# A two-layer attention and expert kernel on eight cores: last quarter by blocks of 128 tokens, wider mask products, new orders

## The chip, the cores and the metric

The kernel runs on the 8 cores of one Trainium2 chip, one launch, each core on its own sequence of 512 tokens with the same weights. The time is that of the slowest core in device microseconds. Nothing is exchanged between the cores.

## What is computed

Two layers, each `x = x + attention(layernorm(x)) * silu(ffn(layernorm(x)))`. Per core x is 512 x 128, with 16 heads of 8 columns.

```python
xn = layernorm(x)                          # layer 0
s  = softmax(causal(rope(q) @ rope(k).T / sqrt(8))) @ v @ Wo.T
g  = silu(xn + expert_w[argmax(xn @ gate_w.T)] @ xn)        # 8 experts, one chosen
x  = x + s * g
xn = layernorm(x)                          # layer 1
s  = softmax(q @ k.T / sqrt(8) + slope * (key - query)) @ v @ Wo.T + bo   # q, k, v with biases
g  = silu(sum over the top 2 of 8 experts of share * relu(xn @ W1[e]) @ W2[e])
x  = x + s * g
```

Layer 0 is causal, so its first half of the tokens needs scores with keys 0 to 255 only. Layer 1 looks at all 512 keys.

## The kernel before

**Staging.** The tokens of a core are 4 blocks of 128. A step works on a half (t = 0 or 1: two blocks, 256 tokens), and the 16 heads are 4 groups (g) of 4 members (m). A layer is, by half: layer norm (`ln`, `xn`), transposition (`xnT`, L773), projections (`proj`, L786), the gate and v products (`gate`, `v`, L795), and `sel`, which spreads a group's heads over the partitions (L814 and L815) and is copied out by ScalarE or VectorE (L979 to L997 and L1199, L1201). Part of the spread keys goes by DMA from `k_rows` to `k_heads` (`kz`, L740). By group and half then: scores `s` (L838), whose row maximum VectorE takes (`row_max`, L1224, L1232, L1235), the maximum's transport to the query rows (`mx` on GpSimd L1327, L1329; `mT` L846 and L1240), the transposed scores `st` (L854) with ScalarE's exponential into `probs` (L1029), the causal mask on GpSimd (L1336, layer 0), the product with v `pv` (L872), its copy `oc` (L1038), and the transposition and division `oT` (L881, L1255, L1257). Per half at the end: `onT` (L889) transposes the heads' output, ScalarE copies it to `o_heads` (L1048), `wo` (L898) is the output product, `gated` (L1282) multiplies it by the gating, `res` (L1291) adds the residual, and SyncE stores (L755). Beside it run the experts: `y0` in layer 0 (L914), and in layer 1 `h` (L928), ScalarE's relu (L1056) and `y1` (L937). Each needs the tokens multiplied by an expert's weight. `xe` does this on GpSimd (L1343) from a row that a DMA spreads, and for four experts of layer 1's first half `near` does it on TensorE and VectorE (L920, L1248). The weights come from the gate chain: 5 small VectorE operations in layer 0 and 16 in layer 1 (L1092 to L1127), then a transposition (`ohT`, L803).

**What sets the order.** Every engine runs one list, which a planner in the file makes before the kernel is built: a list scheduler with a cost in microseconds for each step, PSUM banks by kind (7 in all, 2 for `s`) and a rank for each step from the table `RANK`. The order is fixed then. A step that is not ready holds up everything behind it on its engine. Where the planner sees TensorE idle for over 0.321 us it puts in products that nobody reads (`warm`, L776, 384 bf16 columns into the bank `warm_ps`): 38 of them.

**First scores of layer 0.** For t = 0 a group has three score banks. The first holds four heads of block 0, 128 keys each. The second and third hold two heads each of block 1, 256 keys each. The causal mask is put in by TensorE: a product of a bf16 identity with `mask_b` (128 x 128) covers the diagonal blocks (L835), and the scores are added on it. In a bank of two heads it covers 2 x 128 columns, and the scores come in four products of 128 keys, two of which start their own columns:

```python
return [(m, 1, HCOLS * (m % 2) + P * n, slice(P * n, P * n + P), n == 1) for m in (2 * j - 2, 2 * j - 1) for n in range(2)]
```

**End of layer 1.** `onT` for t = 1 is two transposes into one bank, one copy of 256 columns, two `wo` products into one bank, `gated` and `res` over 256 columns each, and one store of 128 x 256 (128 KB).

## Time and profile before

| | us |
|---|---|
| median of 3 runs (lowest, highest) | 168.28 (167.65, 169.2) |
| the profiled execution, its time | 167.66 |
| its span, slowest core (core 2) | 165.9 |
| spans of the 8 cores | 164.7 to 165.9 |
| TensorE busy, VectorE busy, ScalarE busy in the span | 156.8, 117.6, 104.6 |

The time of an execution is 1.8 us more than its span, which runs from the first to the last instruction of the core. TensorE matmuls overlap, so that its busy time is an upper bound. In the chain of waits each piece is the time by which it moved the end, and that is the better cost of a product: a step of `h`, `y0`, `y1` or `proj` is two records of one fp32 product.

### The profile page before, as it was taken

Reading aid. Unit: us, or ns where it says so; the run is one execution under the profiler, and the core shown is the slowest. Engines: PE = TensorE matmul, PEld = TensorE weight load, DVE = VectorE, ACT = ScalarE, POOL = GpSimd, SP = SyncE. Lnnn points to the kernel's source line nnn. Section 1 sums busy time; section 2 is a strip of 40 time slices with the busy share of each in tenths; the row PEclk is TensorE's granted clock in tenths of the full one; section 3 lists DMA queues with packets and bytes.
Section 4 is the critical chain, followed back from the end, with each engine's and each line's share of the span. In section 5 each row is a group of like instructions: output and inputs, shape, how many; then the busy total and the mean of one; then the engine's idle time right before and its main releaser. Section 6 shows DMA issues by size and latency. Waiting matters only on the chain.

```text
span 165.9 us, 4078 instructions; the slowest of 8 cores (164.7 to 165.9 us)
## 1 busy us (share of the span) xinstructions
PE 156.8 (95%) x1266; PEld 126.1 (76%) x1266; DVE 117.6 (71%) x317; ACT 104.6 (63%) x240; POOL 48.4 (29%) x96
## 2 busy tenths in 40 slices
PE   6589999999999999999988999999999999999992
PEld 3358779887979977768856898877887788789751
DVE  6689567788898985858398988791999089562143
ACT  3955795582649375973583394937882597379830
POOL 7470004359993332201150067000000000001150
PEclk9999999999999999999999999999999999999998
DMA  5882143464009400013512570000000000000001
GB/s 113 216 288 40 30 91 94 102 203 144 6 0 304 205 0 4 2 21 76 122 36 48 117 142 0 0 4 0 0 4 4 0 0 4 0 4 0 0 4 63
DMA packets 7388, 10.33 MB, mean 62 GB/s; under 512 B 900, under 2 KB 6404, under 8 KB 7112
## 3 DMA queue, kind: packets, MB, share of 16 engines
q1 hardware_dynamic: 7216, 9.93, 22.6%
q8 instruction: 12, 0.20, 0.5%
q10 hardware_dynamic: 152, 0.14, 0.5%
q14 instruction: 8, 0.07, 0.2%
HBM read 8.36 MB, written 0.29 MB: 52 GB/s over the span
## 4 chain that ended last, share of the span: by engine, by line
PE 84%; DVE 7%; DMA 2%; issue 2%; ACT 2%; POOL 1%; DVEq 0%; ACTq 0%; POOLq 0%
PE bank L838 16%; PE bank L854 15%; PE bank L872 14%; PE bank L937 8%; PE bank L928 7%; PE bank L914 4%; PE bank L814 2%; DMA x_in<-in_x 2%; PE warm_ps L776 2%; PE bank L881 2%; PE bank L786 2%; PE bank L846 2%; ACT probs L1029 2%; PE bank L835 1%; PE bank L815 1%
## 5 line engine op out<-in xcount | busy, mean ns | idle before, releaser
L1029 ACT ACTIVATE probs<-bank 128x512 f32<-128x512 f32 (+1 forms) x112 | 56.2, 573 | 16.6 <-PE bank L854 11.8
L1235 DVE TENSOR_REDUCE row_max<-bank 128x1 f32<-128x512 f32 x64 | 42.3, 688 | 15.1 <-PE bank L838 14.6
L838 PE MATMUL bank<-k_heads,q_rows 128*128 128x512 f32 (+2 forms) x144 | 52.6, 416 | 0.0
L854 PE MATMUL bank<-q_maxed,k_heads 128*128 128x256 f32 x224 | 41.2, 294 | 0.0
L854 PEld LDWEIGHTS bank<-q_maxed,k_heads 128*128 128x128 f32 x224 | 35.5, 189 | 3.9 <-issue 0.6
L838 PEld LDWEIGHTS bank<-k_heads,q_rows 128*128 128x128 f32 x144 | 24.5, 191 | 2.7 <-issue 1.0
L872 PE MATMUL bank<-probs,v_ext 128*32 128x256 f32 (+1 forms) x448 | 25.1, 366 | 0.3 <-DVE row_max L1235 0.2
L1327 POOL CAST max_part<-row_max 128x8 fp32r<-128x8 f32 x16 | 3.2, 199 | 74.5 <-DVE row_max L1235 53.1
L1056 ACT ACTIVATE hid<-bank 128x256 f32<-128x256 f32 x32 | 12.3, 387 | 15.1 <-PE bank L928 12.6
L1343 POOL TENSOR_TENSOR spread<-xnT,spread 128x256 f32<-128x256 f32 x28 | 20.0, 744 | 6.1 <-DMA spread<-expert_rows 5.1
L872 PEld LDWEIGHTS bank<-probs,v_ext 128*32 128x32 f32 x448 | 14.3, 109 | 9.4 <-issue 2.2
L1232 DVE CUSTOM_DVE_ANT_0 bank<-bank,in_second_s 128x512 f32<-128x512 f32 (+1 forms) x32 | 19.5, 644 | 2.0 <-PE bank L838 1.6
L937 PE MATMUL bank<-hid,in_w_s 128*128 128x256 f32 x64 | 18.6, 382 | 0.0
L928 PE MATMUL bank<-spread,in_w_s 128*128 128x256 f32 x64 | 18.3, 380 | 0.0
L1336 POOL TENSOR_SCALAR_AFFINE_SELECT probs<-probs 128x512 f32<-128x512 f32 x16 | 10.0, 642 | 12.3 <-ACT probs L1029 12.3
L1038 ACT COPY o_sb<-bank 128x256 f32<-128x256 f32 x16 | 6.0, 375 | 10.8 <-PE bank L872 10.8
L928 PEld LDWEIGHTS bank<-spread,in_w_s 128*128 128x128 f32 x64 | 11.6, 190 | 1.5
L937 PEld LDWEIGHTS bank<-hid,in_w_s 128*128 128x128 f32 x64 | 10.8, 189 | 0.9
L1224 DVE TENSOR_REDUCE row_max<-bank 128x2 f32<-128x512 f32 (+1 forms) x12 | 8.2, 688 | 4.4 <-PE bank L838 4.4
L776 PE MATMUL warm_ps<-warm_in 128*128 128x384 bf16 x38 | 9.0, 377 | 1.3 <-DVE warm_in L1073 1.3
L914 PE MATMUL bank<-spread,in_expert_s 128*128 128x256 f32 x32 | 9.8, 387 | 0.0
L1240 DVE TENSOR_TENSOR q_maxed<-bank,q_rows 128x256 fp32r<-128x256 f32 x16 | 6.7, 419 | 2.6 <-PE bank L846 2.6
(131 smaller groups left out, 197.7 us busy)
## 6 DMA issues: line engine op xcount, KB each, us to landing
spread<-expert_rows SPq DMA_DIRECT2D x28, 128.0 KB, 4.3
in_w_s<-in_w SPq DMA_DIRECT2D x2, 1024.0 KB, 8.3
k_heads<-k_rows SPq DMA_DIRECT2D x8, 96.0 KB
in_second_s<-in_second SPq DMA_DIRECT2D x1, 645.5 KB, 9.1
in_rope_s<-in_rope SPq DMA_DIRECT2D x1, 512.0 KB, 6.6
in_expert_s<-in_expert SPq DMA_DIRECT2D x1, 512.0 KB, 9.8
k_heads<-k_rows SPq DMA_DIRECT2D x4, 72.0 KB
in_rows_s<-in_rows SPq DMA_DIRECT2D x1, 258.5 KB, 7.1
```

What stands on the lines that cost most here:

```text
L776: pe.matmul(warm_ps[:, 0:WARM_COLUMNS], warm_in[:, 0:P], warm_in[:, 0:WARM_COLUMNS], start=True, stop=True)
L838: mm = pe.matmul(bank[:, c:c + keys.stop - keys.start], q_rows[:, g, P * qb:P * qb + P], k_heads[:, g, m, keys], start=not over_mask, stop ...
L854: mm = pe.matmul(bank[:, c:c + queries(t, q0)], k_heads[:, g, m, P * kb:P * kb + P], q_maxed[:, g, q0:HCOLS * (t + 1)], start=True, stop=True)
L872: mm = pe.matmul(bank[ROWS * m:ROWS * m + ROWS, HCOLS - n:HCOLS], v_ext[l][:, kb, MEMBERS * g + m, :], probs_of(l, g, t)[:, i, m, c:c + n] ...
L914: pe.matmul(bank[:, 0:HCOLS], col["expert0"][:, D * e:D * e + D], spread[e][:, cols_of(t)], start=e == 0, stop=e == E - 1)\
L928: pe.matmul(bank[:, 0:HCOLS], col["w1"][:, c], spread[e][:, cols_of(t)], start=True, stop=True).then_inc(full, 1)
L937: pe.matmul(bank[:, 0:HCOLS], col["w2"][:, c], hid_of(t, e, f)[:], start=first, stop=last).then_inc(y1_step.sem, 1)
L1029: nc.scalar.activation(probs_of(l, g, t)[:, i, m, 0:n], W.bank(step)[:, 0:n], ACT.Exp, scale=1.0 / SQRT_DK)\
L1056: nc.scalar.activation(hid_of(t, e, f)[:], W.bank(step)[:, 0:HCOLS], ACT.Relu).then_inc(W.free_sem(step), 1)
L1232: ins = dve.tensor_tensor_reduce(out=scores, in0=scores, in1=col["causal"][:, SEQ - n:SEQ], scale=1.0, scalar=LOWEST, op0=ALU.add, op1=ALU ...
L1235: ins = dve.tensor_reduce(most, scores, AX.X, ALU.max)
L1343: nc.gpsimd.tensor_tensor(spread[e][:, c], xnT[l][:, c], spread[e][:, c], ALU.mult).then_inc(xe_done.sem, 1)
```

## The change

Four parts.

1. In the two-head banks of layer 0's first half the mask product now covers the whole bank: `mask_b` is 128 x 256 with zeros in the first half, the mask product has 512 columns, and the scores are two products of 256 keys.
2. The last half of layer 1 (l = 1, t = 1) goes by blocks from `onT` to the store. Block 2 takes the bank `warm_ps`, block 3 the old bank, with five new semaphores. ScalarE copies twice 128 columns, VectorE has four operations of 128 columns in place of two of 256, and SyncE stores two times 128 x 128. No `warm` product is put in from that `onT` on.
3. The planner's costs are changed in small ways (loads, masks, the first products of a step).
4. All 50-odd ranks are new, and with them the order on every engine. 31 `warm` products are left of 38.

```diff
-    return [(m, 1, HCOLS * (m % 2) + P * n, slice(P * n, P * n + P), n == 1) for m in (2 * j - 2, 2 * j - 1) for n in range(2)]
+    return [(m, 1, HCOLS * (m % 2), slice(0, HCOLS), True) for m in (2 * j - 2, 2 * j - 1)]
...
+def by_blocks(l, t):
+    return (l, t) == (1, 1)
...
-    "k": (1557.48, -5367.67), "mT": (-1510.39, -569.57), "layer": -2520.49, "chain": (-5289.95, -1143.06),
+    "k": (2426.04, -5827.15), "mT": (-2052.71, -1025.61), "layer": -5096.63, "chain": (-5495.96, 104.37),
...
-        while start - at > WARM_GAP:
+        while start - at > WARM_GAP and ("onT", 1, 1) not in (s for _, s in filled):
...
-        mask_b, ident_b = sb("mask_b", [P, P], BF16), sb("ident_b", [P, P], BF16)
+        mask_b, ident_b = sb("mask_b", [P, HCOLS], BF16), sb("ident_b", [P, P], BF16)
...
-            for h in HALVES:
-                b = blocks_of(h)
-                sp.wait_ge(*sum_done.at(("res", 1, h)))
-                sp.dma_start(out[:, b], x_out[:, b]).then_inc(out_stored, 16)
-            sp.wait_ge(out_stored, 16 * len(HALVES))
+            sp.wait_ge(*sum_done.at(("res", 1, 0)))
+            sp.dma_start(out[:, blocks_of(0)], x_out[:, blocks_of(0)]).then_inc(out_stored, 16)
+            sp.wait_ge(first_out, 1)
+            sp.dma_start(out[:, HALF:HALF + 1], x_out[:, HALF:HALF + 1]).then_inc(out_stored, 16)
+            sp.wait_ge(*sum_done.at(("res", 1, 1)))
+            sp.dma_start(out[:, HALF + 1:], x_out[:, HALF + 1:]).then_inc(out_stored, 16)
+            sp.wait_ge(out_stored, 16 * 3)
...
-                        n = sum(masked for _, _, _, _, masked in parts)
-                        under = bank[:].rearrange("p (m k) -> p m k", m=n)[:, :, SEQ // n - P:]
-                        pe.matmul(under, ident_b[:], mask_b[:].unsqueeze(1).to_broadcast([P, n, P]), start=True, stop=False,
-                                  skip_group_check=True)
+                        n = len(parts)
+                        k = SEQ // n
+                        pe.matmul(bank[:].rearrange("p (m k) -> p m k", m=n), ident_b[:], mask_b[:, HCOLS - k:].unsqueeze(1).to_broadcast([P, n, k]),
+                                  start=True, stop=False, skip_group_check=True)
...
                     for n in range(HALF):
-                        mm = pe.transpose(bank[:, P * n:P * n + P], o_norm[:, HALF * t + n, :], ident[:])
+                        into = warm_ps if by_blocks(l, t) and n == 0 else bank
+                        mm = pe.transpose(into[:, P * n:P * n + P], o_norm[:, HALF * t + n, :], ident[:])
+                        if into is warm_ps:
+                            mm.then_inc(first_turned, 1)
...
+                        if by_blocks(l, t) and n:
+                            pe.wait_ge(*W.emptied(("onT", l, t)))
+                        into = warm_ps if by_blocks(l, t) and n == 0 else bank
+                        mm = pe.matmul(into[:, D * n:D * n + D], o_heads[:, P * k:P * k + P], col[f"wo{l}"], start=True, stop=True)
+                        if into is warm_ps:
+                            mm.then_inc(first_wo, 1)
...
+                    if by_blocks(l, step[2]):
+                        first, rest = slice(c.start, c.start + P), slice(c.start + P, c.stop)
+                        act.wait_ge(first_turned, 1)
+                        nc.scalar.activation(o_heads[:, first], warm_ps[:, 0:P], ACT.Identity, bias=col["bv"]).then_inc(first_heads, 1)
+                        act.wait_ge(*W.filled(step))
+                        nc.scalar.activation(o_heads[:, rest], W.bank(step)[:, P:2 * P], ACT.Identity, bias=col["bv"]).then_inc(W.free_sem(step), 1)
+                        continue
...
+                        dve.wait_ge(first_wo, 1)
+                        dve.tensor_tensor(gated[:, first], warm_ps[:, 0:D], g_tok[l][:, first], ALU.mult).then_inc(first_gated, 1)
+                        dve.wait_ge(*W.filled(("wo", l, t)))
+                        dve.tensor_tensor(gated[:, last], W.bank(("wo", l, t))[:, D:2 * D], g_tok[l][:, last], ALU.mult)\
+                           .then_inc(W.free_sem(("wo", l, t)), 1)
+                        dve.wait_ge(*bias_step.at(("bias", 1, t)))
+                        dve.wait_ge(first_gated, 1)
+                        dve.tensor_tensor(x_out[:, first], gated[:, first], x_res[:, first], ALU.add).then_inc(first_out, 1)
+                        continue
```

TensorE at the first two-head score bank of layer 0, before:

```order
25 L835 MATMUL bank<-mask_b,ident_b 128x512
26 L838 MATMUL bank<-k_heads,q_rows 128x128 x4
27 L803 MATMUL bank<-ident,weight 8x128 x4
28 L835 MATMUL bank<-mask_b,ident_b 128x2x128
29 L838 MATMUL bank<-k_heads,q_rows 128x128 x4
```

And after, with what now stands ahead of the first bank (L824 and L825 are `sel`, L845 the mask, L848 the scores):

```order
22 L824 MATMUL bank<-k_hi,pick 128x256
23 L825 MATMUL bank<-k_lo,pick 128x256
24 L824 MATMUL bank<-k_hi,pick 128x256
25 L825 MATMUL bank<-k_lo,pick 128x256
26 L824 MATMUL bank<-k_hi,pick 128x256
27 L825 MATMUL bank<-k_lo,pick 128x256
28 L824 MATMUL bank<-k_hi,pick 128x256
29 L825 MATMUL bank<-k_lo,pick 128x256
30 L845 MATMUL bank<-mask_b,ident_b 128x512
31 L848 MATMUL bank<-k_heads,q_rows 128x128 x4
32 L813 MATMUL bank<-ident,weight 8x128 x2
33 L845 MATMUL bank<-mask_b,ident_b 128x512
34 L848 MATMUL bank<-k_heads,q_rows 128x256 x2
```

The four key pieces of the second half stand ahead of the first scores; before, two of them did (and two came after the second bank). The two-head bank has three products in place of five.

TensorE where layer 0's last scores are done, before (L872 is `pv`, L846 `mT`, L854 `st`, L914 `y0`):

```order
200 L838 MATMUL bank<-k_heads,q_rows 128x384
201 L854 MATMUL bank<-q_maxed,k_heads 128x256
202 L854 MATMUL bank<-q_maxed,k_heads 128x128
203 L854 MATMUL bank<-q_maxed,k_heads 128x256
204 L854 MATMUL bank<-q_maxed,k_heads 128x128
205 L854 MATMUL bank<-q_maxed,k_heads 128x256
206 L854 MATMUL bank<-q_maxed,k_heads 128x128
207 L914 MATMUL bank<-spread,in_expert_s 128x256
208 L872 MATMUL bank<-probs,v_ext 32x256 x12
209 L872 MATMUL bank<-probs,v_ext 32x128 x4
```

After (L848 `s`, L935 `y0`, L882 `pv`, L856 `mT`, L864 `st`):

```order
194 L848 MATMUL bank<-k_heads,q_rows 128x384
195 L935 MATMUL bank<-spread,in_expert_s 128x256 x2
196 L882 MATMUL bank<-probs,v_ext 32x256 x12
197 L882 MATMUL bank<-probs,v_ext 32x128 x4
198 L882 MATMUL bank<-probs,v_ext 32x256 x12
199 L882 MATMUL bank<-probs,v_ext 32x128 x4
200 L856 MATMUL bank<-identr,max_part 128x128 x2
201 L864 MATMUL bank<-q_maxed,k_heads 128x256 x3
202 L864 MATMUL bank<-q_maxed,k_heads 128x128
```

Five `st` of group 2, which stood ahead of the run of `pv`, now stand behind it, and the `pv` of group 0 has moved from 30 rows earlier into the run.

VectorE in the last quarter of layer 1, after (L1312 and L1314 are `gated`, L1318 and L1331 `res`); before, these were two rows, L1282 and L1291, of 128x256:

```order
245 L1312 TENSOR_TENSOR in_expert_s<-warm_ps,xnT 128x128
246 L1314 TENSOR_TENSOR in_expert_s<-bank,xnT 128x128
247 L1318 TENSOR_TENSOR x_in<-in_expert_s 128x128
248 L1331 TENSOR_TENSOR x_in<-in_expert_s 128x128
```

The residual of the first block stands between the gating and the residual of the second.

## Rows read from the trace of the kernel before

**Rows 1.** The page: busy by engine, and the group of exponentials (L1029).

```profile
PE 156.8 (95%) x1266; PEld 126.1 (76%) x1266; DVE 117.6 (71%) x317; ACT 104.6 (63%) x240; POOL 48.4 (29%) x96
...
L1029 ACT ACTIVATE probs<-bank 128x512 f32<-128x512 f32 (+1 forms) x112 | 56.2, 573 | 16.6 <-PE bank L854 11.8
```

**Rows 2.** Windows: length, busy of PE, PEld, DVE, ACT, POOL, granted clock, DMA.

```profile
55.00:60.00 5.00, 5.00 (x36) 4.72 (x34) 4.88 (x16) 2.77 (x6) 0.41 (x1) 1.00 0.20 82
...
80.00:85.00 5.00, 4.20 (x28) 3.39 (x27) 3.13 (x10) 3.02 (x10) 1.85 (x3) 1.00 0.47 106
85.00:90.00 5.00, 4.32 (x21) 3.32 (x21) 4.32 (x15) 2.51 (x7) 1.03 (x2) 1.00 0.29 61
```

**Rows 3.** The chain, 17 to 32 us: start, us, what.

```profile
17.59 0.38 PE bank L835
...
20.58 0.32 PE bank L814 x2
20.90 0.12 PE bank L815 x2
21.02 1.08 PE warm_ps L776 x6
...
25.73 0.23 PE bank L835
...
26.36 0.12 PE bank L835
26.49 0.40 PE bank L838 x4
...
31.19 0.29 PE bank L838
```

**Rows 4.** Timeline, ScalarE and VectorE, 20 to 24 us; in brackets the idle time before.

```profile
20.30 1.49 ACT L997 CAST k_heads<-bank 24x256 fp32r<-24x256 f32 x4
...
23.28 0.69 DVE L1224 TENSOR_REDUCE row_max<-bank 128x4 f32<-128x512 f32 x1 [1.22 <-PE bank L838]
```

**Rows 5.** The chain, 47 to 74 us.

```profile
47.81 1.65 PE bank L872 x32
...
69.54 0.65 POOL probs L1336
...
73.86 0.41 PE bank L889 x2
```

**Rows 6.** Timeline, 66 to 95 us.

```profile
66.12 3.35 ACT L1029 ACTIVATE probs<-bank 128x512 f32<-128x512 f32 x7
...
84.43 0.35 PE L814 MATMUL bank<-k_hi,pick 32*128 32x256 f32 x1 [0.80 <-ACT k_rows L988]
...
88.08 0.38 PE L803 MATMUL bank<-ident,weight 128*8 128x128 f32 x2 [0.68 <-DVE weight L1127]
...
89.59 5.33 DVE L1235 TENSOR_REDUCE row_max<-bank 128x1 f32<-128x512 f32 x8 [0.37 <-PE bank L838]
```

**Rows 7.** The chain, 83 to 97 us: in the gate chain, and products behind it.

```profile
83.86 0.42 DVE spread L1248
...
88.46 0.86 PE bank L937 x4
...
95.74 0.47 PE bank L854 x4
```

**Rows 8.** Timeline of the last quarter's ScalarE and VectorE.

```profile
161.41 0.48 ACT L1048 ACTIVATE o_heads<-bank,in_second_s 128x256 f32<-128x256 f32 x1 [1.19 <-PE bank L889]
...
162.76 0.42 DVE L1282 TENSOR_TENSOR in_expert_s<-bank,xnT 128x256 f32<-128x256 f32 x1 [0.58 <-PE bank L898]
163.29 0.42 DVE L1291 TENSOR_TENSOR x_in<-in_expert_s 128x256 f32<-128x256 f32 x1
```

**Rows 9.** The two stores: issue time in ns, and us from issue to landing.

```profile
L755 SPq DMA_DIRECT2D out<-x_in x2: 337/338/338, 162.2 to 163.7; - x2
...
out<-x_in SPq DMA_DIRECT2D x2, 128.0 KB, 1.7
```

35 lines of the change are left out of this document (22 added, 13 removed), and 9 rows, old and new, of the table RANK.

## The prediction

> **What bounds the kernel.** I read the page first. TensorE is busy 156.8 of 165.9 us, VectorE 117.6, ScalarE 104.6 [rows 1]. Busy matmuls overlap, so I went on to the chain of waits, where a piece's length is what it really cost. From 17.59 us, the first score bank, nearly every piece is TensorE, until two places: the end of layer 0, where the chain runs over ScalarE's exponentials and GpSimd's masks (66 to 70 us) [rows 5, 6], and the start of layer 1's second half, where it runs over VectorE's gate operations for 7 us (81 to 88 us). The windows show the second: TensorE is busy 4.20 and 4.32 of 5 us, against 5.00 before it [rows 2]. The timeline puts names to it: 0.80 us idle before a `sel` that waits for ScalarE, and 0.68 us before the transposition L803 that waits for the last gate operation [rows 6]. A smaller place is the head: TensorE runs six `warm` products at 21.02 us because it has nothing to do [rows 3]. So time goes down in three ways only: less work on TensorE in the full stretches, work pulled forward into those idle places, or a shorter tail behind the last product.
>
> **Part 1, the masks.** A two-head bank costs 0.12 (mask, 256 columns) + 0.40 (four scores) = 0.52 us [rows 3]. The new one has a mask of 512 columns, 0.23 us where it follows products of its own kind [rows 3], and two products of 256 columns. The trace has no score product of 256, but `st` is one of the same types and width: four take 0.47 us, 0.12 each [rows 7]. Sum 0.23 + 0.24 = 0.47, a saving of 0.05. There are 8 such banks. The two of group 0 lie in the waiting of the head, so 6 count: 0.3 us. The ends are 0 (all hidden) and 8 x 0.17 = 1.4 us (if the wider mask were free), and I stay by the rows.
>
> The old scores of 128 keys take 0.10 us each and 256 columns 0.12 [rows 3, 7], so width is nearly free here and the number of products is what costs. A rule speaks against the merge: the Trainium skill, "TensorE: Matmul & The Clock Gate", Back-to-back issue gap, gives an isolated gap of 134 cycles for 128 columns and 262 for 256, and at 2.4 GHz that is 56 and 109 ns, so merging four products would save nothing and the wider mask would be pure cost. As an estimate from that page a bank would go from 0.33 to 0.43 us, 0.8 us lost over eight. The same section's sustained 81 ns for pairs of weight load and product of 128 columns lies nearer the 0.10 of the trace. I go by the trace and keep the other as a rival.
>
> **Part 2, the head's order.** Now all four key pieces of the second half stand ahead of the first bank; two stood behind the second bank. Each `sel` is 0.22 us (0.32 + 0.12 for two [rows 3]), and the extra two go into the wait for the first bank, which I expect 0.15 later than 17.59. What matters is ScalarE: the placement of group 1's keys (four copies, 1.49 us from 20.30 [rows 4]) stood behind the copies of those two `sel`, and group 1's first bank waits for it and the `q` copy behind it. VectorE idles 1.22 us for that bank [rows 4]. Adding up ScalarE's copies in the new order brings that bank forward by 0.6 us, and the warm products ahead of it go from six to four. From there to the first scores of the second half (31.19 [rows 3]) the new list holds two `sel` (0.44) and one `st` (0.2) less, of which one `sel` and the `st` only come later, and the masks' 0.3. Sum 0.6 + 0.44 + 0.2 + 0.3 = 1.5. VectorE has nine maxima and three additions in that stretch and only its 1.22 of idle to give. I take **-1.2**, ends 0 and -1.9.
>
> **Part 3, the second half of layer 0.** The `pv` of group 0 (1.65 us at 47.81 [rows 5]) and five `st` (0.2 each) leave the stretch of scores and go behind it. TensorE has 2.6 us less to do there, but VectorE is busy 4.88 of 5 [rows 2], so that the last score comes about 1.0 earlier, not 2.6. Then the bill comes: ScalarE has 13 exponentials behind the run of eight `pv` instead of eight. Seven take 3.35 us, 0.48 each [rows 6]; 13 are 6.2, and with the copies between them (1.9) 8.1, from 4.9 us after the last score, since the copy of the run's result stands first. The last exponential ends at 58.3 + 4.9 + 8.1 = 71.3 without the head's gain, where it ended at 66.12 + 3.35 = 69.47 [rows 6]: 1.8 later. Two masks of 0.65 [rows 5] stand behind it as before. But the `near` products and an `sel` that stood behind now stand ahead of `onT`, so that `onT` (73.86 [rows 5]) is 0.4 later and the second half's gate product 0.3. I take **+0.3**, ends -1.0 and +1.8.
>
> **Part 4, the gate chain.** VectorE's `near` of expert 3 (0.42 in the chain at 83.86 [rows 7]) stood between the gate operations and now stands ahead of them: **-0.4**. Ends 0 and -0.4.
>
> **Part 5, work pulled into the idle place.** TensorE idled 0.80 + 0.68 us there [rows 6]. In the new list two more `y1` (0.43 each, from 0.86 for two [rows 7]) and two more `sel` (0.22 each) stand ahead of the transposition that ends the gate chain. They are gone from what follows: 0.86 + 0.44 = **-1.3**. What could eat it is VectorE: eight maxima take 5.33, 0.67 each [rows 6]. From 88 to 149 us it has 64 of them (43 us) and some 7 us of other work, and idles some 2.3 us in each of three runs of `pv`, since only two score banks are in flight: 57 of 61. It has room for 1.3, not for much more. Ends 0 and -1.8.
>
> **Part 6, the last quarter.** ScalarE's copy of 256 columns takes 0.48 and ends at 161.89 [rows 8]. With two copies of 128 the first starts one transposition earlier, and the second ends about when the old one did. Behind that copy stands one product instead of two, 0.2 less. VectorE had 0.42 + 0.42 and a gap of 0.11 between them [rows 8]; now gating, residual of block 2 and residual of block 3 of 128 columns follow (not in the trace: each between half of 0.42 and all of it, an estimate of 0.28, and 0.2 where one overlaps the next): 0.7 against 0.95. So the last sum is ready 0.45 earlier. SyncE however issues the store of block 2 first, 0.34 us [rows 9], and block 2's sum is ready only 0.2 ahead of block 3's, so that the last store starts 0.3 earlier. It moves 64 KB in place of 128. The transfer took 1.7 us from issue to landing [rows 9]; half the bytes are worth between 0 and 0.25. Sum **-0.4**, ends +0.3 (if three stores in flight get in each other's way) and -0.7. The warm products there ran beside ScalarE's copy and cost nothing.
>
> The Trainium skill, "DMA: Bandwidth & Descriptors", Anatomy of one DMA, has a fixed 2.0 us and the bytes at 436 GB/s, and as an estimate from it 64 KB less are worth 0.15 us; its rule to coalesce below 64 KB would speak for one store. Sum by it: the same to 0.1 us.
>
> **The sum.** -1.2 + 0.3 - 0.4 - 1.3 - 0.4 = -3.0 us. Against it stands what no row shows: every engine has a new list, and TensorE has no wait worth naming from 31 to 66 and from 88 to 155 us, so a new list can only lose there. I allow 1.0 us, a third of the gain; ends 0 and 3. Forecast -2.0 us on the profiled execution, 167.66 to 165.7. That execution lies 0.6 below the median of 168.28, so on the median it is **166.3 us**, 1.2% less. A measurement of this kernel tells about 1% from no change.
>
> **Rivals.**
> 1. *The other engines take it back.* In layer 0's second half VectorE is at 4.88 of 5, and in layer 1 at 57 of 61; a few waits of 0.2 to 0.4 us on score banks would use up parts 2, 4 and 5. Left are the masks and the tail, 0.3 + 0.4: 168.28 - 0.7 = 167.6. For it: the load just named. Against it: TensorE's work really falls, and VectorE had idle time in the head and in each `pv` run.
> 2. *The merged scores cost more than four small ones* (the page's rule above, as a mechanism: a product of 256 takes twice one of 128). At 0.12 for 256 columns and, were the small ones 0.06, the bank would lose 0.1 in place of saving 0.05: -2.0 + 0.3 + 0.8 = -0.9, 167.4. Against it: four took 0.40.
> 3. *Slower: ScalarE's pile at the end of layer 0.* If exponentials come not at the pitch of 0.48 but at the group's mean of 0.573 [rows 1] with waits between them, and the copies likewise, the 8.1 us become 9.6, the last one ends 3.3 later, and layer 1's scores, which need all keys, start that much later with nothing for TensorE to do. With two masks' 0.65 that is +3.9; the head (-1.2), the tail (-0.4) and half a us elsewhere remain, the work pulled forward is lost in the idle: +1.8, 170.1. It decides from the point where the last exponential of layer 0 ends after 73 us. Against it: seven of these ran at 0.48 in just this place.
>
> **Chances.** Forecast 0.46, rival 1 0.34, rival 2 0.06, rival 3 0.14. So faster by over 1% 0.46, within 1% 0.40, slower by over 1% 0.14. The range: the low end is the sum without the allowance and 0.4 more for the ends of the masks and stores, 168.28 - 3.4 = 164.9. At the high end it takes in rivals 1 and 2 and a small loss, 168.5, and leaves out rival 3 and little else.
>
> **What would show it.** Right: two-head banks of 0.47 in the chain, the first scores of the second half near 30.0, TensorE busy above 4.6 of 5 in the windows where it was 4.20 and 4.32, the first score of layer 1 about a us earlier, the last store issued 0.3 earlier relative to the last `oT`. Wrong: the chain running over VectorE or ScalarE between 31 and 60 or 95 and 150 us (rival 1), banks of over 0.52 (rival 2), the last exponential of layer 0 after 73 us and an idle TensorE behind it (rival 3).

## The result: no gain, 0.5% slower

The changed kernel takes 168.86 us (median; 167.49 to 171.11), the kernel before in the same session 167.63. The ratio is 1.0047, 95% interval 1.0024 to 1.0069. I had forecast 166.3 with a range of 164.9 to 168.5. The time lies just outside the range, and the direction is wrong. The forecast started from 168.28 for the kernel before, so that as a ratio it was 0.988, and the miss is 1.7%. Executions in which the cores of one die were over 1% longer at a lower clock are left out of the ratios and of all medians of core spans below.

The spans of all cores after the change show what the medians hide:

```profile
core: us from the first to the last instruction, mean granted TensorE clock
core 0: 166.4 us, clock 0.990
core 1: 164.3 us, clock 0.998
...
core 5: 163.9 us, clock 0.998
...
core 7: 167.3 us, clock 0.989
```

Before, the eight spans lay between 164.7 and 165.9. Now they lie between 163.9 and 167.3: the best core is 0.8 faster than the best before, the slowest 1.4 slower, and the time is that of the slowest. Over all executions the typical core has 165.0 us in both kernels, but the slowest core of an execution went from 165.7 to 166.9 (medians; the kernel before as timed beside the first four experiments).

The page of the slowest core (core 7), against [rows 1]:

```profile
PE 158.4 (95%) x1243; PEld 125.7 (75%) x1243; DVE 115.5 (69%) x319; ACT 103.4 (62%) x241; POOL 48.1 (29%) x96
...
PEclk9999999999779999999999999999999999999999
...
L935 PE MATMUL bank<-spread,in_expert_s 128*128 128x256 f32 x32 | 10.5, 422 | 1.9 <-POOL spread L1385 1.9
```

There are 23 TensorE products fewer (16 in the masks, 7 warm). The row of tenths has a place at 42 to 50 us where TensorE's granted clock is down, and one `y0` product (L935) waited 1.9 us for GpSimd. The chain of waits, against [rows 3, 5], says for what:

```profile
24.89 0.23 PE bank L845
25.12 0.23 PE bank L848 x2
...
25.80 0.46 ACT probs L1050
26.26 3.50 DMA expert_rows<-ohT
...
32.94 7.16 DMA spread<-expert_rows
40.24 0.58 POOL spread L1385
40.93 1.27 POOL spread L1385 x2
42.29 0.74 POOL spread L1385
43.17 0.67 PE bank L935 x2
```

The first two pieces are a two-head bank: 0.23 + 0.23 = 0.46 us, where 0.47 was forecast. Then the chain leaves TensorE for 17 us: the gate's rows are stored (3.50 us), issued by SyncE, and land 7.16 us after their issue. GpSimd multiplies, and only then does `y0` run. In the chain before, this stretch was TensorE's alone. The windows of the same core (columns as in [rows 2]) give the price:

```profile
35.00:40.00 5.00, 4.91 (x40) 3.78 (x39) 4.25 (x16) 1.09 (x3) 2.85 (x6) 1.00 0.77 145
40.00:45.00 5.00, 3.14 (x20) 2.83 (x19) 2.60 (x10) 2.88 (x8) 4.76 (x7) 0.93 0.62 119
45.00:50.00 5.00, 5.00 (x22) 4.35 (x22) 3.32 (x10) 1.01 (x4) 4.90 (x10) 0.73 0.01 2
```

TensorE loses 1.86 us in idle, and behind it the granted clock is 0.73 of full speed on average: it stood at the lower level, 1.2 GHz, from 44.3 to 47.7 us. That is half of 3.4 us of work, 1.7 us more.

A second loss is at the end. The timeline of SyncE's queue on a disturbed core (2) and on a clean one (5), each with its three stores:

```profile
160.46 0.34 SPq L761 DMA_DIRECT2D out<-x_in  x1
161.31 0.34 SPq L763 DMA_DIRECT2D out<-x_in  x1
161.69 2.05 SPq L765 DMA_DIRECT2D out<-x_in  x1
```

```profile
160.55 0.34 SPq L761 DMA_DIRECT2D out<-x_in  x1
161.40 0.34 SPq L763 DMA_DIRECT2D out<-x_in  x1
161.78 0.43 SPq L765 DMA_DIRECT2D out<-x_in  x1
```

From the last `onT` to the end it is 4.5 us on cores 1, 5 and 6 (4.9 to 5.1 before, so -0.4 as forecast), and 5.6 to 6.1 on the five others. The view of the DMA queues from 161 to 166 us says what differs. On core 2 there is a line that core 5 lacks:

```profile
DMA  0039950705820000000010000078100000000000
...
q1 hardware_dynamic: 432, 0.26, 17.2%
q8 instruction: 1, 0.02, 1.8%
...
out<-x_in SPq DMA_DIRECT2D x2, 64.0 KB, 3.2
```

A packet of 16 KB of program code runs among the stores (1.5 us long, from 161.9), the DMA engines stand idle for 1.6 us ahead of their last work, and the two stores of 64 KB land 3.2 us after their issue. On core 5 they take 1.6, and its piece of code had come at 159.0.

### The profile page after: what moved, and what is told of

It reads as the page before. It is cut to its first block, busy times and chain, and to the rows that moved or that the text cites. A ratio compares the mean times of both kernels' runs of the same rounds, so it can differ in the third digit from the quotient of the medians.

```text
span 167.3 us, 4038 instructions; the slowest of 8 cores (163.9 to 167.3 us)
## 1 busy us (share of the span) xinstructions
PE 158.4 (95%) x1243; PEld 125.7 (75%) x1243; DVE 115.5 (69%) x319; ACT 103.4 (62%) x241; POOL 48.1 (29%) x96
## 4 chain that ended last, share of the span: by engine, by line
PE 79%; DMA 8%; ACT 5%; issue 2%; SPq 2%; POOL 2%; DVE 1%; ACTq 0%; POOLq 0%; DVEq 0%
PE bank L848 14%; PE bank L864 14%; PE bank L882 12%; PE bank L949 8%; PE bank L958 8%; DMA spread<-expert_rows 4%; PE bank L935 4%; PE bank L796 4%; PE bank L824 2%; PE bank L805 2%; DMA expert_rows<-ohT 2%; SPq L759 2%; ACT k_heads L1024 2%; POOL spread L1385 2%; PE bank L891 2%
## 5 line engine op out<-in xcount | busy, mean ns | idle before, releaser
L1050 ACT ACTIVATE probs<-bank 128x512 f32<-128x512 f32 (+1 forms) x112 | 56.8, 575 | 23.1 <-PE bank L864 13.3
L848 PE MATMUL bank<-k_heads,q_rows 128*128 128x512 f32 (+3 forms) x128 | 52.9, 456 | 0.3 <-ACT k_heads L1018 0.3
L864 PE MATMUL bank<-q_maxed,k_heads 128*128 128x256 f32 x224 | 40.6, 291 | 0.0
L864 PEld LDWEIGHTS bank<-q_maxed,k_heads 128*128 128x128 f32 x224 | 35.4, 190 | 4.1 <-issue 1.1
L848 PEld LDWEIGHTS bank<-k_heads,q_rows 128*128 128x128 f32 x128 | 23.7, 194 | 4.9 <-issue 2.1
L882 PE MATMUL bank<-probs,v_ext 128*32 128x256 f32 (+1 forms) x448 | 25.0, 366 | 0.0
L882 PEld LDWEIGHTS bank<-probs,v_ext 128*32 128x32 f32 x448 | 14.3, 109 | 8.6 <-issue 1.8
L958 PE MATMUL bank<-hid,in_w_s 128*128 128x256 f32 x64 | 19.1, 384 | 0.0
L935 PE MATMUL bank<-spread,in_expert_s 128*128 128x256 f32 x32 | 10.5, 422 | 1.9 <-POOL spread L1385 1.9
L949 PEld LDWEIGHTS bank<-spread,in_w_s 128*128 128x128 f32 x64 | 10.9, 189 | 0.9
L786 PE MATMUL warm_ps<-warm_in 128*128 128x384 bf16 x31 | 8.4, 430 | 1.3 <-DVE warm_in L1101 1.3
L935 PEld LDWEIGHTS bank<-spread,in_expert_s 128*128 128x128 f32 x32 | 6.0, 207 | 2.7 <-issue 2.3
```

The lines of the kernel that those rows point to most:

```text
L848: mm = pe.matmul(bank[:, c:c + keys.stop - keys.start], q_rows[:, g, P * qb:P * qb + P], k_heads[:, g, m, keys], start=not over_mask, stop ...
L864: mm = pe.matmul(bank[:, c:c + queries(t, q0)], k_heads[:, g, m, P * kb:P * kb + P], q_maxed[:, g, q0:HCOLS * (t + 1)], start=True, stop=True)
L882: mm = pe.matmul(bank[ROWS * m:ROWS * m + ROWS, HCOLS - n:HCOLS], v_ext[l][:, kb, MEMBERS * g + m, :], probs_of(l, g, t)[:, i, m, c:c + n] ...
L935: pe.matmul(bank[:, 0:HCOLS], col["expert0"][:, D * e:D * e + D], spread[e][:, cols_of(t)], start=e == 0, stop=e == E - 1)\
L949: pe.matmul(bank[:, 0:HCOLS], col["w1"][:, c], spread[e][:, cols_of(t)], start=True, stop=True).then_inc(full, 1)
L958: pe.matmul(bank[:, 0:HCOLS], col["w2"][:, c], hid_of(t, e, f)[:], start=first, stop=last).then_inc(y1_step.sem, 1)
```

## The experiments

All are timed beside the kernel before, on the same chip as it. "Core" is the span of the typical core, "slowest" that of the slowest core, medians over a kernel's executions, in us. The experiments ran in five sessions on four chips, and the kernel before varied with them: slowest core 165.7 beside the runs named x, 165.9 beside y, 166.2 beside z and beside o, 166.7 beside p. So runs of two sessions are compared by their ratios. Theory A: the experts' rows of layer 0 come too late for the new orders. Theory C: three stores disturb each other. Theory F: the last piece of TensorE's code falls among the stores.

| run | ratio (95%) | core | slowest |
|---|---|---|---|
| the change | 1.0047 (1.0024 to 1.0069) | 165.0 | 166.9 |
| x3 new orders alone | 1.000 (0.998 to 1.002) | 164.7 | 165.8 |
| x4 masks and last quarter alone | 0.998 (0.996 to 1.000) | 164.1 | 165.2 |
| z3 masks alone | 1.001 (0.998 to 1.005) | 164.85 | 166.5 |
| x2 change, one last store | 1.001 (0.999 to 1.004) | 164.7 | 166.1 |
| x1 change, experts reordered | 1.015 (1.012 to 1.018) | 165.15 | 168.4 |
| y4 x2, maxima first | 0.998 (0.995 to 1.002) | 164.6 | 166.1 |
| y1 change, longer code | 0.999 (0.996 to 1.002) | 164.45 | 165.85 |
| z1 y1, both lists eased | 1.007 (1.004 to 1.010) | 164.5 | 167.0 |
| z2 x4, longer code | 0.997 (0.994 to 1.001) | 164.25 | 165.8 |
| y3 old kernel, no rows | 0.996 (0.992 to 0.999) | 165.0 | 165.5 |
| y2 new orders, no rows | 0.988 (0.980 to 0.996) | 163.5 | 163.9 |
| z5 y1, no rows | 0.981 (0.978 to 0.985) | 162.5 | 162.95 |
| p1 old kernel, bf16 rows | 0.995 (0.992 to 0.997) | 165.2 | 165.75 |
| p2 + new orders | 0.986 (0.983 to 0.990) | 163.8 | 164.4 |
| p3 + masks | 0.988 (0.984 to 0.992) | 163.9 | 164.8 |
| p4 change, bf16 rows | 0.987 (0.983 to 0.991) | 163.7 | 164.8 |
| o1 p4, longer code | **0.982 (0.979 to 0.985)** | 162.5 | 163.1 |
| o2 z2, bf16 rows | 0.989 (0.986 to 0.992) | 164.0 | 164.3 |

### First four: the parts apart, and two suspects

> The changed kernel's orders on all engines, with the masks and the last quarter of the kernel before. Prediction's terms: head -1.2, end of layer 0 +0.3, gate chain -0.4, work pulled forward -1.3, allowance +1.0, in all -1.6 us, ratio 0.990. Theory A: the head's 2.4 us are given back where the rows of the experts are late and at the end of layer 0, first score of layer 1 at 86.3 to 88.9 us as in the changed kernel: between -0.3 and +0.8 us, ratio 0.998 to 1.005.

> The kernel before with its own ranks, costs and orders, with the wider masks and the last quarter by blocks alone (no warm product behind the last onT). Prediction's terms: masks -0.3, last quarter -0.4, in all -0.7 us, ratio 0.996. Theory C (third store): masks -0.3, last quarter +0.5 to +1.2 on the cores where the third store is slow, so that the slowest core is 0.2 to 0.9 us later, ratio 1.001 to 1.005; two-head banks of 0.46 to 0.47 us in the chain.

The orders alone are worth nothing (forecast -1.6), the parts alone -0.4 us. So the change as a whole is worse than its two pieces added, which no term of mine allows for. Without the new orders the last piece of code came 0.8 to 1.0 us behind the last `onT` on seven cores (159.6 to 162.7 us), and they took 4.5 to 4.8 us from there to the end. In the orders alone the span of core 0 was 163.3 us, that of core 7 166.7: the spread of the cores comes with the orders.

```diff
-            sp.wait_ge(first_out, 1)
-            sp.dma_start(out[:, HALF:HALF + 1], x_out[:, HALF:HALF + 1]).then_inc(out_stored, 16)
-            sp.wait_ge(*sum_done.at(("res", 1, 1)))
-            sp.dma_start(out[:, HALF + 1:], x_out[:, HALF + 1:]).then_inc(out_stored, 16)
+            sp.wait_ge(first_out, 1)
+            sp.wait_ge(*sum_done.at(("res", 1, 1)))
+            sp.dma_start(out[:, blocks_of(1)], x_out[:, blocks_of(1)]).then_inc(out_stored, 16)
```

> The changed kernel with the last 256 tokens in one store of 128 KB behind both residuals; all else by blocks as changed. Theory C (three stores within 3 us get in each other's way): the issue of the last store is back at 0.34 to 0.45 us on all cores and its landing at 1.7 to 1.9; from the last onT to the end 4.6 to 4.8 us on every core (4.5 on three cores and 5.6 to 6.1 on five in the changed kernel); the time is 0.7 to 1.2 us under the changed kernel's, ratio 0.998 to 1.000. Rival (the long landings belong to those cores, not to the third store): the last landing stays at 2.8 to 3.3 us on cores 0, 2, 3, 7, and the ratio stays at 1.004 to 1.006. My prediction's own term would have one store 0.1 to 0.3 us slower than two.

Half right. The issue was back at 0.34 us everywhere, but cores 2 and 4 still took 5.3 and 5.0 us from the last `onT` to the end, against 4.5 on the other six. On those two a piece of code lay in that stretch too (at 160.7 and 162.9 us). So the late landings are not due to the third store; the long issue (up to 2.05 us) was seen only with three.

```diff
+listed(POOL, xe_first, [xe_first[e] for e in (1, 0, 2, 3, 4, 5, 6, 7)])
```

> The changed kernel, in which GpSimd multiplies the experts of layer 0's first half in the order 1, 0, 2, 3, 4, 5, 6, 7 in place of 1, 0, 2, 4, 6, 5, 7, 3; nothing else moves. Theory A (the experts' rows come late, and GpSimd's list puts expert 3 behind them, though TensorE wants it fourth): the 1.86 us wait of TensorE ahead of the fourth y0 product at 43.17 us on the slowest core is gone on every core, no window between 40 and 50 us has a granted clock under 0.97, layer 0's last exponential ends under 69.5 us on all cores (68.8 to 71.4 in the changed kernel), and the time is 1.0 to 1.5 us under the changed kernel's, about 0.998 of the kernel before. Rival B (the pile of 13 exponentials behind the last scores sets the end of layer 0 anyway): the wait goes, but the last exponential still ends some 12 us after the last score, and of 1.9 us under 0.5 is left: ratio 1.002 to 1.005.

The wait ahead of the fourth `y0` was gone (cores 2 and 6 waited 1.2 and 1.4 us for the third), but the kernel became the slowest of all. The timeline of TensorE on core 3, its only wait of over 0.3 us between 38 and 60 us, and the windows behind it:

```profile
47.56 0.44 PE L867 MATMUL bank<-identr,max_part 128*128 128x128 f32 x2 [2.85 <-POOL max_part L1382]
```

```profile
44.00:46.00 2.00, 0.71 (x4) 0.26 (x2) 1.39 (x5) 0.08 (x1) 1.75 (x3) 1.00 0.24 53
46.00:48.00 2.00, 0.44 (x3) 0.44 (x4) 0.00 (x0) 0.00 (x0) 1.92 (x5) 1.00 0.01 4
48.00:50.00 2.00, 2.00 (x9) 1.74 (x9) 1.29 (x4) 0.00 (x0) 2.00 (x4) 0.69 0.00 0
50.00:52.00 2.00, 2.00 (x9) 1.55 (x8) 1.42 (x5) 1.67 (x3) 1.43 (x3) 0.50 0.63 160
```

Now the transport of the second group's maxima (`mx`, on GpSimd) stood behind four products whose rows had not landed, and all engines but GpSimd stopped. TensorE lost 2.85 us and then 2 x 0.31 + 2 x 0.50 = 1.6 us of full-speed work to the clock. The rows are late as before, the place that pays is another.

### Rows and code, one at a time

```diff
-                    pe.matmul(warm_ps[:, 0:WARM_COLUMNS], warm_in[:, 0:P], warm_in[:, 0:WARM_COLUMNS], start=True, stop=True)
+                    for c in range(0, WARM_COLUMNS, P if step[2] < 8 else WARM_COLUMNS):
+                        to = c + (P if step[2] < 8 else WARM_COLUMNS)
+                        pe.matmul(warm_ps[:, c:to], warm_in[:, 0:P], warm_in[:, c:to], start=True, stop=True)
```

> The changed kernel, three stores kept, in which the first 8 warm products of 384 columns are each done as three of 128 columns: the same work at the same place in the head, but 32 more instructions in TensorE's code. Theory F (TensorE's code comes in pieces of 16 KB by the same DMA engines as the stores; the new kernel has fewer TensorE instructions, so that its last piece now comes 2.4 to 2.8 us behind the last onT, among the stores, on five cores): with 32 instructions more the last piece comes 2 to 3 us earlier on every core, ahead of the last onT; the last store's issue is 0.43 us and from the last onT to the end it is 4.5 to 4.8 us on all eight cores (5.6 to 6.1 on five cores now); ratio 1.000 to 1.002. Rival (it is the third store itself): the issue stays at 1.3 to 2.0 us on some cores, ratio 1.004 to 1.006.

As theory F has it, on all eight cores. The last piece of code came 3.0 to 3.2 us ahead of the last `onT`, and from there to the end it was 4.5 us everywhere; the ratio fell by 0.006, 1.0 us, and the two intervals do not touch. Over the profiles of all twenty kernels, core by core, a piece that began before the last `onT` or up to 1.4 us behind it cost at most 0.3 us at the end; each of the 28 that began 2.4 to 3.2 us behind it cost 0.4 to 1.6. Core 2, which had 2.05 us for its last issue and 3.2 to landing:

```profile
L765 SPq DMA_DIRECT2D out<-x_in x1: 430/430/430, 163.6 to 163.6; - x1
...
DMA to landing us min/median/max: 1.5/1.7/1.7
```

```diff
                 else:
                     t, e = step[2:]
+                    if l == 0:
+                        continue
...
-                    pool.wait_ge(spread_in[l, t, e], 16)
-                    nc.gpsimd.tensor_tensor(spread[e][:, c], xnT[l][:, c], spread[e][:, c], ALU.mult)
+                    if l:
+                        pool.wait_ge(spread_in[l, t, e], 16)
+                    nc.gpsimd.tensor_tensor(spread[e][:, c], xnT[l][:, c], spread[e][:, c] if l else xnT[l][:, c], ALU.mult)
```

> The new orders with the old masks and the old last quarter, and without the experts' rows of layer 0: no DMA of them, and GpSimd multiplies the tokens by themselves in the same operations and places. Theory A (the rows come late, by another amount on each core, and TensorE and GpSimd wait for them in order): all eight cores are now alike, the last score of layer 0 ends at 56.2 to 57.0 us (56.2 to 59.6 with the rows), no clock under 0.97 before 150 us, the largest span 163.4 to 164.2, ratio 0.984 to 0.990. Rival (the spread over the cores has another cause, such as the fetching of code): the last scores still lie 2 us or more apart, ratio 0.995 to 1.000.

> The kernel before, without the experts' rows of layer 0, as in the run before this one. Theory A: the old orders have the scores 2.7 us later against the same rows and never wait for them, so nothing changes: last score of layer 0 at 59.6 to 60.2 us, ratio 0.997 to 1.001. The difference to the run before this one is then what the new orders are worth with rows in time: 1.5 to 2.5 us, against the 1.6 us of my prediction for all the orders. Rival (DMA traffic slows both alike): ratio under 0.99 here too.

> The whole change, with the longer TensorE code, and without the experts' rows of layer 0 (no DMA of them, GpSimd multiplies the tokens by themselves in the same operations and places). If the late rows and the place of the last piece of code are all that kept the change from its forecast, this has the new orders' 0.988 less the masks' 0.3 and the last quarter's 0.4 us: ratio 0.982 to 0.986, spans of 162.2 to 163.5 on all eight cores, from first score of layer 1 to last pv 70.6 us as in the changed kernel (the 1.3 us that I forecast for work pulled forward are missing there in any case).

Theory A in all three. With the new orders the last score's maximum ended between 56.0 and 56.7 us on all cores (56.8 to 59.4 in the change), the clock never fell ahead of the last quarter, and the eight spans lie within a us:

```profile
core 0: 163.4 us, clock 0.994
...
core 5: 164.1 us, clock 0.997
core 6: 163.2 us, clock 1.000
```

The old orders gained 0.4%, a little more than I had expected. With the longer code and no rows, the whole change is at 0.981, slightly better than I had expected.

One caution: GpSimd's product takes 0.61 us here (both inputs the same tile) in place of 0.73, so GpSimd was also relieved. But core 0 of the run with one last store had its full rows in time by luck, with products of 0.74, no wait of TensorE over 0.3 us between 30 and 60 us, and its span was 162.5 us, that of the cores without rows.

### The parts on the old orders

> The kernel before with the wider masks alone. My prediction's term: two-head banks of 0.47 us in place of 0.52, -0.3 us, ratio 0.998; first scores of layer 0's second half 0.3 us earlier or a little more. The rival of the prediction (merged scores cost more): +0.8 us, 1.005. Theory A adds: with the scores earlier against the same rows, no more than 0.2 us of it is lost.

> The kernel before with its own orders, the wider masks, the last quarter by blocks with three stores, and the 32 more instructions in TensorE's head. Theory F: the last piece of code comes ahead of the last pv products, from the last onT to the end 4.5 us on all cores (4.5 to 4.8 with the last piece 0.9 us behind the last onT), masks -0.3: ratio 0.994 to 0.997. Rival (nothing but noise between this and the run without the longer code): 0.9978.

The masks alone bring the first scores of the second half from 31.4 to 30.5 us, three times my term, and the two-head bank costs 0.47, and yet the time is that of the kernel before. Its profiled execution is short on every core (163.6 to 164.5 us), but over all executions the spread of the cores grew from 1.7 to 2.3 us and the slowest core's median is 166.5. The three parts with the longer code stay unclear too (0.994 to 1.001), with a spread of 2.5 us. Neither run decides anything by itself. In the two profiles with the masks and the last quarter on the old orders TensorE also waits for `mx` on three cores each (0.4 to 1.0 and 0.3 to 0.9 us), as it does on no core in the profile of the kernel before: the 0.8 us by which the masks bring the scores forward is enough to meet late rows. The later runs with smaller rows say more.

### Can the lists be eased?

```diff
+move(POOL, ("mx", 0, 1, 1), ("xe", 0, 1, 7))
```

> The changed kernel with one last store, and on GpSimd the maxima of the second half's second group two places earlier, ahead of two products for the experts of that half. Theory A (in the slow cores the late rows hold up these maxima, and by them TensorE): the last score of layer 0 is 0.5 to 1.4 us earlier on the cores where it was late (57.2 to 58.1 us with one store), unchanged at 55.7 on the others, and the clock falls on no core; ratio 0.994 to 1.000 against 1.0014 with one store alone. Rival (TensorE's wait just moves to the y0 products of the second half, which stand behind the same rows): last scores as before at 57.2 to 58.1, ratio 1.000 to 1.003.

> The changed kernel with the longer TensorE code of the padded run, and on GpSimd the first half's experts in the order 1, 0, 2, 3, 4, 6, 5, 7 and the maxima of the second group ahead of three products for the experts of the second half: both places at which a late row held TensorE up are eased at once, where each alone only moved the wait to the other. Theory A: TensorE waits under 0.5 us between 40 and 50 us on every core, last score of layer 0 at 55.7 to 57.5 us, largest span 162.4 to 164.5, ratio 0.985 to 0.993. Rival (GpSimd has no room at all there, so that a late row holds up something whatever its order): one or more cores still at 58 to 60 us, ratio 0.995 to 1.000.

No. In the first the wait of `mx` went, and three cores kept that of the fourth `y0` (last maxima at 58.1 to 59.4 us). In the second, with expert 3 multiplied fourth and not last and the maxima ahead of one more product, the wait went on to the first `y0` of the second half. Core 7, its two waits of more than 0.5 us from 44 to 52 us:

```profile
45.35 0.44 PE L878 MATMUL bank<-identr,max_part 128*128 128x128 f32 x2 [1.02 <-POOL max_part L1393]
51.48 1.04 PE L957 MATMUL bank<-spread,in_expert_s 128*128 128x256 f32 x2 [1.79 <-POOL spread L1407]
```

The rival fits here: on the core that had its full rows in time (core 0 with one last store), GpSimd works without a break from 32.4 to 48.0 us, and a row that is late by 2 us is paid by somebody.

### Rows of half the bytes

In layer 0 one expert is chosen, so the weights are 0 or 1 and bf16 holds them exactly. The rows go to tiles that layer 1's `hid` uses later.

```diff
-        ohT = [sb("ohT0", [E, SEQ]), sb("ohT1", [P, SEQ])]
+        ohT = [sb("ohT0", [E, SEQ], BF16), sb("ohT1", [P, SEQ])]
+        narrow = [h[:].bitcast(BF16) for h in hid] + [sb(f"narrow{e}", [P, SEQ], BF16) for e in range(HID, E)]
...
-                    sp.dma_start(spread[e][:, c], rows_dram[l][e:e + 1, c].to_broadcast([P, n]))
+                    sp.dma_start((spread[e] if l else narrow[e])[:, c], rows_dram[l][e:e + 1, c].to_broadcast([P, n]))
```

> The changed kernel with the longer TensorE code, and with the experts' rows of layer 0 in bf16 in place of fp32 (the weights there are 0 or 1, so that the result stays the same): as many packets, half the bytes, 64 KB a row in place of 128. If the bytes are what makes the rows late: from issue to landing under 4.5 us on every core, last score of layer 0 at 55.6 to 56.5 us on all cores as without rows, ratio 0.982 to 0.988. If it is a fixed latency or the number of packets: landings of 5 to 7 us remain, last scores between 56 and 60 us, ratio 0.996 to 1.002 as with the longer code alone.

> The kernel before with its own orders, the wider masks, the last quarter by blocks, the longer TensorE code, and the rows of layer 0 in bf16. Nothing waits for the rows in the old orders, so half the bytes are worth 0 to 0.4 us: ratio 0.993 to 0.998 against 0.9973 without them. The rival, that less DMA traffic speeds either order up: 0.990 or less.

The first is the fastest kernel that leaves nothing out of the computation, 164.87 us against 168.01. The row DMAs of core 3, from issue to landing (the tile `hid`, 12 of the 16), and the windows where the change had lost its time:

```profile
DMA to landing us min/median/max: 2.8/2.9/4.4
```

```profile
40.00:45.00 5.00, 5.00 (x34) 4.61 (x33) 4.61 (x15) 3.80 (x9) 4.48 (x9) 1.00 0.04 12
45.00:50.00 5.00, 5.00 (x31) 4.43 (x30) 4.77 (x17) 3.69 (x9) 3.22 (x7) 1.00 0.48 133
```

In the change the layer-0 rows took 6.5 us in the median on core 7 and between 5.2 and 6.5 on the eight cores (before 3.5 to 5.2); with bf16 rows the medians are 2.9 to 4.0. The fastest row of any run took 2.8 us at either size, so it is not the time of a row by itself that fell but what came on top of it. Rows of half the bytes can still be late: in the runs below a core's median is up to 5.3. That the traffic of all cores together makes the rest is argued and not tested. The Trainium skill, "DMA: Bandwidth & Descriptors", Anatomy of one DMA, has for DMAs that GpSimd issues a fixed part of 2.0 us and the bytes at 436 GB/s; an estimate by that is 2.3 us for 128 KB and 2.15 for 64 KB, nearly the same. These are issued by SyncE, and the fastest agree with it in that the size hardly counts, at 2.8 us; for the medians of 5.2 to 6.5 and 2.9 to 4.0 the measurement decides. (GpSimd's product with a bf16 row also takes 0.67 us in place of 0.73.)

I had expected 0.993 to 0.998 for the second run; 0.989 is the rival's (0.990 or less). But it has the masks in it, which bring the old orders' scores 0.9 us earlier against their rows: without the smaller rows one of its cores was at 165.9 us, with them none over 164.1.

### The parts, with rows of half the bytes

> The kernel before with nothing changed but the bf16 rows of layer 0. Nothing waits for rows in the old orders: as without rows at all, ratio 0.993 to 0.998, first score of the second half at 31.0 to 31.5 us.

> The run before this one with the new orders, old masks and old last quarter. Rows in time: as without rows, ratio 0.986 to 0.990; against the run before this one -1.2 to -1.7 us (my prediction had -2.6 for the orders ahead of its allowance of 1.0, so -1.6 with it). Rival (half the bytes are still too late for the new orders): spread of the cores over 2 us, ratio 0.995 or more.

> The run before this one with the wider masks. My prediction's term is -0.3 us (six banks of 0.05); the first scores of the second half came 0.75 us earlier in the pairs measured so far, so I expect -0.6 to -0.8 us, ratio 0.982 to 0.986. The last quarter is then worth what lies between this and 0.9819: 0 to 0.4 us.

> The whole change with the bf16 rows and without the 32 more instructions in TensorE's code. Theory F: the last piece of code comes at or behind the last onT, on some cores among the stores; there the last quarter takes 5.3 to 6.1 us in place of 4.5, and the slowest core sets the time: 0.5 to 1.2 us more than with the longer code, ratio 0.985 to 0.989. Rival (the late piece was a consequence of the stalls in layer 0): 0.981 to 0.983 as with it.

On the old orders alone the smaller rows give 0.5%, as expected, though TensorE waits for no row there. The new orders are worth 165.2 - 163.8 = 1.4 us, as expected. The masks bring the first scores of the second half forward by 0.7 us (29.7 to 28.9), also as expected, and yet the kernel with them is not faster: my expectation failed there. Two things cost it. The 16 products fewer put the last piece of code at 160.9 to 162.9 us on six of its eight cores. On core 4, in the window 161 to 166 us, with the old two stores:

```profile
q8 instruction: 1, 0.02, 1.3%
...
out<-x_in SPq DMA_DIRECT2D x2, 128.0 KB, 2.2
```

From the last `onT` to the end it took 5.8 us, against 4.9 where the piece came earlier. And the smaller rows were late again on some cores. Core 4, the slowest (165.5 us), had a median of 5.3 us from issue to landing, and TensorE's waits on it from 30 to 60 us are (L916 is `y0`):

```profile
PE bank L916 <- POOL spread L1345: 1.4, 2, 1.2
```

Core 5 waited 0.9 us in the same place, and on both it was 1.7 us longer from the second half's first score to layer 1's than on the cores with rows in time. The last run of the four shows the code in the whole change: 5.5 to 6.0 us at the end on seven cores without the longer code (4.5 on the eighth), 4.5 to 4.7 with it. Between the two kernels lie 0.9 us by their ratios (0.987 and 0.982), whose intervals just overlap; one core without the longer code also waited 0.7 us for a row.

## Why the prediction was wrong

The stretches of a typical core: to the first score maximum of layer 0's second half; from there to layer 1's first; from there to the last `pv`; from the last `pv` to the end. All in us.

| | head | to layer 1 | layer 1 | end |
|---|---|---|---|---|
| before | 31.4 | 56.0 | 70.9 | 7.1 |
| forecast | -1.2 | -0.1 | -1.3 | -0.4 |
| the change | 28.6 | 57.7 to 60.3 | 70.7 | 6.6 to 8.3 |
| o1 (rows in time, longer code) | 28.7 | 56.5 | 70.6 | 6.7 |

**The step that failed** is the one under "The sum": "TensorE has no wait worth naming from 31 to 66 ... so a new list can only lose there. I allow 1.0". The allowance was named for waits that no row shows, but it was sized as a third of the gain and not from a row. That a wait threatened could have been read from the trace before, though not its size, which differs by core. Part 2 moved the scores forward against a chain that it did not touch: gate, 3.5 us of storing the rows, their issue, their landing, GpSimd. In the old trace GpSimd's first products for the experts began at 36.35 us and found their rows there; in the new order they began at 33.51, with most of the rows issued from 29.8 us on (core 7), where it had been 30.0 (core 2 of the kernel before). Against the same stretch with rows in time (56.5 us), the price was 1.2 to 3.8 us by core, 3.8 on the slowest (1.9 of waiting and 1.7 of the lower clock), and the allowance covered 1.0. The runs without rows and with bf16 rows show this cause; easing the lists shows that it is the rows and not one place in a list.

**Part 6** was right in its mechanism and wrong in its upper end. The last issue comes 2.45 us after the last `onT` where it came 2.78 before ([rows 8, 9]), and the clean cores end 0.4 earlier. Half the bytes were worth under 0.1 us of it (1.64 to 1.69 us to landing on the clean cores, 1.7 before). I had put the worst at +0.3, "if three stores in flight get in each other's way". Against the 4.9 us of the kernel before it was +0.7 to +1.2 on five cores, and not the stores alone did it but a piece of code, which came late since the kernel has 46 TensorE instructions fewer (23 products, each with its weight load). This cost is in no engine's list.

**Part 1.** The bank's price was right (0.46 to 0.47), and rival 2 is out: by the rule of the Trainium skill, "TensorE: Matmul & The Clock Gate", Back-to-back issue gap, the bank would have become dearer, but two products of 256 columns took 0.23 to 0.24 us. The gain was over twice the 0.3. From the first bank to the first score maximum of the second half it is 14.04 us in the kernel before and 13.41 with the masks alone, within 0.02 on every core: 0.63. Eight banks of 0.05 are 0.4 of it, so the two of group 0, which I had left to the waiting, count too. The rest is in the `st` behind a bank, a term that I had at nothing. Two of them took 0.23 us behind four scores of 128 keys, and 0.18 behind two of 256 in the run with the masks alone (core 0), at four places:

```profile
29.98 0.23 PE bank L854 x2
```

```profile
28.71 0.24 PE bank L838 x2
28.94 0.18 PE bank L854 x2
```

**Part 2.** The head gained 2.7, more than its outer end of 1.9, and the mechanism was right in one half only. I had the first bank 0.15 later than before. It came earlier, since the copies of the keys that it waits for were earlier in ScalarE's list: at 16.2 to 16.7 us in the new orders (medians of eight kernels with them), against 17.3. On core 7, against 17.59 in [rows 3]:

```profile
16.32 0.32 PE bank L845
```

From there on the orders gained 1.08 us (12.96 in place of 14.04) and the masks 0.63 more (12.33), 1.7 against the sum of 1.5 that I had cut down to VectorE's 1.22 us of idle. That idle was one wait; ahead of all its maxima of the first half VectorE had 4.4 us of it, and 1.4 after the change:

```profile
L1224 DVE TENSOR_REDUCE row_max<-bank 128x2 f32<-128x512 f32 (+1 forms) x12 | 8.2, 688 | 4.4 <-PE bank L838 4.4
```

```profile
L1252 DVE TENSOR_REDUCE row_max<-bank 128x2 f32<-128x512 f32 (+1 forms) x12 | 7.9, 686 | 1.4 <-PE bank L848 1.4
```

**Parts 3 and 4.** With rows in time the stretch of scores is 1.4 us shorter (I had 1.0). The last exponential ends 11.9 us after the last score's maximum (9.3 before; I had 13.0), which is the pile that I described, about 1 us smaller than sized. Rival 3 stayed out: it ended at 71.4 us on the slowest core, not after 73. What missed is the part behind it: from the last exponential to layer 1's first score it went from 18.2 to 17.5 us, -0.7, where the two parts together needed -1.9 (-1.5 to get from 1.8 later to 0.3 later, and -0.4). So from the second half's first score to layer 1's it is +0.5 in place of -0.1.

**Part 5.** The idle place did shrink. From 80 to 90 us TensorE is now idle for 0.56 us on core 7, against 1.48 in [rows 2]:

```profile
80.00:85.00 5.00, 5.00 (x30) 4.45 (x28) 2.32 (x8) 2.94 (x8) 2.31 (x5) 1.00 0.44 107
85.00:90.00 5.00, 4.44 (x29) 3.11 (x27) 4.17 (x17) 4.40 (x14) 0.50 (x1) 1.00 0.15 33
```

The wait for the last gate operation is gone on every core. But parts 4 and 5 took 1.7 us out of a place that held 1.48 on core 2 and 1.2 on the typical core (78 to 91 us), and 0.5 of it stayed, as waits for copies of keys and queries. The products pulled forward save no more than the idle that they fill. The gain is within the 0.7 above and the 0.3 by which layer 1 got shorter (70.6 in place of 70.9), not 1.3 behind it.

**Rival 1**, the gain taken back, came nearest, but it had 167.6, 0.4% faster, and took the wrong road: not VectorE's or ScalarE's load took the gain back, but late rows, through GpSimd's list, and the code. The sum without the allowance, -3.0, is close to what o1 got (164.87 against 168.01). That is luck: the head gave 1.5 more, the rest as much less.

## What to carry to other kernels

A change that speeds up one stretch should be laid against the chains that it leaves alone: list what arrives by DMA in that stretch, when it is issued and landed, and which engine's in-order list waits for it. A row's landing in one trace is one draw; on eight cores the latest decides, so look at the spans of all cores before the median, since a gain of the typical core can hide behind a spread that grew. And when a data path is late by a little, halving its bytes can do what reordering its readers can't.

## What was unexpected of the hardware

- Program code comes in pieces of 16 KB over the DMA engines that also store the output. Near the end each took 0.9 to 1.5 us here. Among the last stores one cost 1.1 to 1.6 us in the change (5.6 to 6.1 against 4.5), with the last store's issue going from 0.43 to as much as 2.05 us. 32 more TensorE instructions in the head put it 3 us ahead of the last `onT` and gave 1.0 us. That a wait of TensorE decides on which side of it a piece falls (0.3 us ahead of the last `onT` or 2.5 behind, in the same kernel on different cores) is my reading and not tested.
- The DMAs of the same 128 KB rows took 3.4 to 7.2 us in one execution of one core. Over all profiles the fastest row took 2.8 us at 128 KB and at 64 KB alike, but the median by core was 3.3 to 6.9 at 128 KB and 2.9 to 5.3 at 64 KB. What makes them slow at a given moment is open.
- After some waits of TensorE in the middle of full work the granted clock stood at 1.2 GHz for a while (44.3 to 47.7 us in the change), which cost 1.7 us of work on top of the wait. Between 30 and 60 us it did so on all four cores with a wait of over 2 us (2.18 to 2.85), and on five of the ten whose longest was 1.5 to 2 us: after one of 1.58, but not after one of 1.95.
